# Turning the sums of the unit ahead before, not behind, the unit's own down-projection

**Profiler page.** The page is one execution under the profiler, slowest core; times in us unless marked ns, Lnnn a source line. Parts: engine busy times, 40 slices in busy tenths (PEclk is TensorE's granted clock), DMA queues, the critical chain, the costliest instruction groups (busy, mean ns, idle before and its releaser), DMA issues.

```text
span 416.1 us, 10797 instructions
## 1 busy us (share of the span) xinstructions
PE 336.0 (81%) x3756; PEld 261.2 (63%) x3756; DVE 325.0 (78%) x862; ACT 249.6 (60%) x592; POOL 262.7 (63%) x372
## 2 busy tenths in 40 slices
PE   0599999999989998999865969399899999998300
PEld 0366666676657776777653757288788888996200
DVE  2478998999999999999982978257678887875367
ACT  1257888888847785677563436145566665664280
POOL 3385677767746898687758777204647777777600
PEclk9999999999969997899995969779999999999955
DMA  3979499961000000010101153354367766741397
GB/s 85 283 228 372 146 390 389 389 234 53 15 2 2 30 27 27 14 30 27 30 26 40 51 203 129 89 195 113 94 235 259 257 229 228 269 176 50 100 348 202
DMA packets 40468, 63.13 MB, mean 152 GB/s; under 512 B 5888, under 2 KB 25216, under 8 KB 40416
## 3 DMA queue, kind: packets, MB, share of 16 engines
q1 hardware_dynamic: 34288, 52.81, 36.8%
q0 software_dynamic: 4544, 9.38, 6.8%
q10 hardware_dynamic: 1584, 0.27, 0.4%
HBM read 17.39 MB, written 30.11 MB: 114 GB/s over the span
## 4 chain that ended last, share of the span: by engine, by line
PE 33%; POOL 26%; issue 14%; DVE 12%; ACT 10%; DMA 3%; POOLq 0%; DVEq 0%; SPq 0%; ACTq 0%
POOL token_sums L738 14%; POOL expert_rows L658 8%; PE ps L1315 5%; PE ps L1269 5%; PE ps L1304 3%; PE ps L1334 2%; ACT c_sb L897 2%; PE ps L1325 2%; DVE row_max L1088 2%; DVE x_sb L1222 2%; PE ps L1351 2%; PE ps L1374 2%; PE ps L1375 2%; PE ps L1376 2%; ACT w_hi L840 2%
## 5 line engine op out<-in xcount | busy, mean ns | idle before, releaser
L658 POOL DMA_INDIRECT expert_rows<-c_sb,pos x64 | 63.8, 996 | 17.0 <-issue 17.0
L738 POOL DMA_INDIRECT token_sums<-prob,y_at x40 | 39.5, 987 | 34.5 <-DVE prob L1192 23.3
L1152 DVE TENSOR_TENSOR prob<-ps,probT 128x512 f32<-128x512 f32 x55 | 37.6, 690 | 19.7 <-ACT probT L849 12.8
L849 ACT ACTIVATE probT<-ps 128x512 f32<-128x512 f32 x55 | 32.7, 599 | 32.6 <-PE ps L1376 24.7
L700 POOL TENSOR_TENSOR k_mask<-k_st,head_mask 128x512 f32<-128x512 f32 x32 | 33.5, 1045 | 27.1 <-ACT k_st L813 26.8
L1269 PE MATMUL ps<-k_mask,qT 32*64 32x256 f32 x512 | 45.6, 427 | 5.2 <-DVE prob L1094 4.5
L738 POOL DMA_INDIRECT token_sums<-probT,y_at x38 | 37.9, 998 | 17.5 <-issue 10.4
L1088 DVE TENSOR_REDUCE row_max<-ps 128x16 f32<-128x1024 f32 x32 | 39.1, 1221 | 12.6 <-PE ps L1269 12.3
L856 ACT ACTIVATE h_hi<-prob 128x512 fp32r<-128x512 f32 x55 | 34.5, 629 | 23.1 <-DVE prob L1152 23.1
L1158 DVE TENSOR_TENSOR h_lo<-prob,h_hi 128x512 fp32r<-128x512 f32 x55 | 37.7, 691 | 9.8 <-ACT h_hi L856 7.7
L821 ACT ACTIVATE probT<-ps 128x512 f32<-128x512 f32 x64 | 35.1, 595 | 9.1 <-PE ps L1315 8.9
(11 more groups left out here) (203 smaller groups left out, 971.1 us busy)
## 6 DMA issues: line engine op xcount, KB each, us to landing
expert_rows<-zeros SPq DMA_DIRECT2D x35, 520.0 KB, 5.6
wbuf_hi<-w_hi SPq DMA_DIRECT2D x12, 384.0 KB, 2.7
wbuf_lo<-w_lo SPq DMA_DIRECT2D x12, 384.0 KB, 3.1
c_sb<-expert_rows SPq DMA_DIRECT2D x12, 260.0 KB, 2.7
w_raw<-in_L_ffn_We_dram SPq DMA_DIRECT2D x24, 128.0 KB, 4.6
xT_hi<-w_hi SPq DMA_DIRECT2D x7, 384.0 KB
xT_lo<-w_lo SPq DMA_DIRECT2D x7, 384.0 KB
c_sb<-token_sums SPq DMA_DIRECT2D x8, 256.0 KB, 4.4
```

What stands on the lines that cost most here:

```text
L658: pool.indirect_dma_start(out=xs, out_offset=bass.IndirectOffsetOnAxis(pos[:, k, i:i + 1], 0), in_=c_sb[:, i, :], in_offset=None).then_inc ...
L738: pool.indirect_dma_start(out=ys, out_offset=bass.IndirectOffsetOnAxis(y_at[:, s, k:k + 1], 0), in_=yrows(s)[:, k * D:(k + 1) * D], in_off ...
L1152: dve.tensor_tensor(h[:, q % 2, :], ps[:, up_bank(q, 1), :], act_g[:, q % 2, :], ALU.mult).then_inc(h_done, 1)
```

**Starting point.**

| | us |
|---|---|
| median of 3 runs | 418.51 (418.02 to 419.2) |
| profiled execution | 417.88, span 416.1 |
| TensorE busy | 336.0 (81%) |
| VectorE busy | 325.0 (78%) |
| GpSimd busy | 262.7 (63%) |
| scatters of token sums (line 738), 78 | 77.4 busy |

**Task.**

```python
x = x + tanh(g_xattn[0]) * xattn(ctx_1024, layernorm(x))
xf = layernorm(x).reshape(4096, 128)
gates = sigmoid(xf @ Wg)                       # 8 experts
vals, idx = top_k(gates, 2); vals = vals / vals.sum(-1, keepdims=True)
shared = (silu(xf @ Ws1) * (xf @ Ws3)) @ Ws2   # 128 -> 256 -> 128
routed = sum over the two experts e of vals * (silu(xf @ We1[e]) * (xf @ We3[e])) @ We2[e]
out = x + tanh(g_ffn[0]) * (shared + routed) / 3
```

**Patch.** In unit n, TensorE's `turn_sums(n - 1)` moves ahead of `down(n)`, behind the raising of the next units. VectorE's `add_sums(n - 1)` moves with it, between the multiplications of `hidden` and its splitting of the low parts. Unit 5 (`BEFORE - 1`) keeps its order. No operation is added or taken away. That two shared units run last is the same in both kernels.

```diff
-            def hidden(units):
+            def hidden(units, between):
                 ...
                     dve.tensor_tensor(h[:, q % 2, :], ps[:, up_bank(q, 1), :], act_g[:, q % 2, :],
                                       ALU.mult).then_inc(h_done, 1)
+                between()
                 for q in raised:
                     dve.wait_ge(h_hi_done, q + 1)
                     ...
-                hidden(raised_in(n))
-                if n >= TURN_FROM and n != BEFORE - 1:
-                    add_sums(n - 1)
+                def sums():
+                    if n >= TURN_FROM and n != BEFORE - 1:
+                        add_sums(n - 1)
+
+                hidden(raised_in(n), sums)
                 ...
-            attention_steps(step, lambda: hidden([0]))
+            attention_steps(step, lambda: hidden([0], lambda: None))
                 ...
                 if n != BEFORE - 1:
-                    down(n)
                     if n >= TURN_FROM:
                         turn_sums(n - 1)
+                    down(n)
```

**Outcome.** Run time went down by 0.86%.

| | before | after |
|---|---|---|
| median of 10 runs, us | 418.36 (416.84 to 419.2) | 415.06 (412.11 to 415.75) |
| ratio after to before | | 0.9914, 95% interval 0.989 to 0.9939 |
| profiled execution, us | 417.88, span 416.1 | 415.75, span 413.3 |
| TensorE / VectorE / GpSimd busy, us | 336.0 / 325.0 / 262.7 | 336.9 / 324.3 / 262.3 |

The kernel became faster by 0.9% (0.6 to 1.1%), that is 3.6 us by the ratio (2.6 to 4.6). The work of the engines is the same; it only lies earlier.

A forecast was written before the change was run, and what follows sets the result against it. GpSimd's continuous scatter chain from the first large slot was taken as the bound; the copy's 1.38 us and the small slots' 0.3 us start it about 1.7 us earlier: 418.5 - 1.7 = 416.8 us, range 415.7 to 418.2.

The forecast's parts named there:

- What bounds the stage: Experts' stage: GpSimd issues 64 remaining scatters end to end, one per 1.26 us; only the first large slot's arrival counts.
- the gathers hang behind the last scatter: End of the experts' stage: gathers and final sums wait for the last of GpSimd's scatters.
- The copy ahead of two splits, 1.38 us: First large slot: VectorE's copy starts at about 307.55 us instead of 308.93, 1.38 us earlier.
- The small slots, put at 0.3 us: Small slots ahead: the 0.42 us copy fits VectorE's 0.70 us idle; TensorE nearly full, so only 0.3 us gain.
- TensorE's half: Sums turned before the down-projection are ready when the multiplications end, so VectorE's copy can start then.
- The later low parts: Before the down-projection: low parts come 0.68 us later, which it should not feel, being behind a whole raising.
- The way to a slower kernel that the forecast named: Twelve large units: about 0.45 us exposed in each starves GpSimd, near 421 us; slower by over 0.3% given 0.07.
- 3.3 us of slack at the last slot: Last slot: copy done at 387.59 us waits until 390.91 for GpSimd; 3.3 us of slack cover the shift.

**Why the prediction missed.**

The forecast was 416.8 us, 1.7 us faster, within 415.7 to 418.2. Measured was 415.06, 3.3 us faster by the medians (3.6 by the ratio), below that range. The mechanism was right in the main; one term of the sum was put at a quarter of its size, and a part of the rest stays open. Slots are counted from 0; slots 0 to 6 have 256 rows and are called small, slot 7 is the first large one, of 512.

- **Main cause of the measured gain.** GpSimd scatters the routed sums from the first 512-row slot to the slot before the last with nothing but the 0.30 us of issue between scatters, before and after, and the end hangs on when that chain starts: 309.90 us before, 307.65 after. It starts earlier because VectorE copies the turned sums before it splits off the low parts, not after. With VectorE's order changed alone and TensorE left as it was, the ratio to before was 0.9921 (0.9889 to 0.9954), against 0.9914 for the whole change; with TensorE's order alone 1.0037 (1.0001 to 1.0072), no gain.
- **What bounds the stage: right, with two slips.** The forecast said that only the arrival of the first large slot counts. With the new order in all units behind that slot's copy, and the old order up to it, the ratio was 0.9996 (0.997 to 1.0023). It also said that the gathers hang behind the last scatter; they hang behind those of the slot before the last, in both kernels. And not every scatter takes 1.26 us from start to start: ten before and nine after lasted over 1.05 us instead of 0.96. Neither slip changes the forecast sum. The chain holds only just after the change: at the tenth large slot VectorE's copy, which led its scatter by 0.54 us before, now releases it, so a still earlier start would meet TensorE's pace there (read from the trace, not tried).
- **The copy ahead of two splits, 1.38 us: right in size.** From the turning of slot 9's rows to the copy of the first large slot's sums it took 10.91 us before and 9.51 after, 1.40 less; with the new order only from the unit of that copy on, 1.37 less.
- **The small slots, put at 0.3 us: the step that failed. This term was mis-sized; it measured 1.2 us.** The step read "TensorE is nearly full there". Its matmuls were indeed busy for 8.53 of the 8.73 us from the turning of slot 4's rows to that of slot 7's, but the turnings came 2.80 to 3.12 us apart, and 2.59 to 2.67 after the change: TensorE had been held to VectorE's pace, whose loop over a small slot still had the copy of 0.42 us between the split and the next rows. From the turning of slot 4's rows to that of slot 9's it took 18.96 us before and 17.74 after; with the new order only in the units ahead of the first large copy, 17.73, and that kernel was 1.3 us faster than before (0.1 to 2.5). The Trainium skill ("Perfetto Trace Analysis", "Identifying the Most-Contended Engine") says that matmul occupancy is a poor measure of how close TensorE is to its limit, and names the share of weight loads as one of the measures to use instead. This trace agrees: from slot 4 to slot 7 the weight loads were busy for 7.73 of 8.73 us before (89%, where the matmuls showed 98%) and for 7.76 of 7.85 after (99%), and the stretch became 10% shorter.
- **TensorE's half: credited, and not needed.** The forecast let the sums be turned early so that the copy could follow the multiplications. With VectorE's order changed alone, the copy of the first large slot waited 0.45 us for TensorE and came 0.54 us later than with both halves, counted from the turning of slot 9's rows; the time did not show it (ratio 0.9921 against 0.9914).
- **The later low parts: right that the down-projection does not feel them.** In the trace after, TensorE waited for them once in the whole stage, for 0.33 us at 277.89 us, ahead of the first copy of routed sums; before, it waited twice, for 1.2 us in all. The way to a slower kernel that the forecast named, 421 us by exposed low parts or transposes in each large unit, did not occur: the copies of the first nine large slots came 5.0 us apart in both kernels.
- **3.3 us of slack at the last slot: used up, without cost.** The last copy, instead of moving ahead with the rest, came at 387.49 us (387.17 before), and GpSimd waited 0.43 us for it beyond the issue. The chain of waits does not pass there: the first gathers wait only for the slot before the last. It is luck that the forecast did not pay for this: it took the slack from a copy that stays where it was, and did not ask what could hold that copy back. Ahead of it TensorE was idle for 2.23 us until a load of weights had landed, and its granted clock was 0.54 for the next 3.6 us.

Together the two terms, small slots and first large copy, give 1.22 + 1.40 = 2.6 us, the near end of the interval of the whole change (2.6 to 4.6). With 1.2 us in place of 0.3 the forecast would have been 415.9 us. Whether the time holds more than these two terms is open. In the profiled executions the chain from the first large scatter to the last scatter of the slot before the last took 79.75 us before and 78.84 after, 0.9 less, because fewer scatters in it were longer than 0.96 us. The kernels with VectorE's new order in the large units took 78.8 to 79.2 us for that chain, those with the old order 79.1 to 79.8. That is one execution of each, and the kernel with the new order only behind the first large slot took 79.02 us and was not measurably faster, so such an effect is neither shown nor excluded.

**What to carry to other kernels.**

When an engine's output feeds the stage that bounds the kernel, place it ahead of work that nothing waits for yet; here a copy of 0.4 to 0.7 us overtook splits of 0.7 to 1.5 us for which TensorE did not have to wait even so. Before calling an engine full, measure the distance from one recurring instruction to the next and look for the small waits of the engine that feeds it; the matmuls' busy share of 98% hid a pace set by VectorE. When a change reorders two engines, run each half alone: here VectorE's order carried the gain, and TensorE's, alone, cost 1.5 us (0.0 to 3.0).

**What was not expected of the hardware.**

TensorE ran out of work late in the stage. In the kernel after, it was idle for 2.23 us before the raising of one of the last small slots. The stretches around it (us, busy time and instructions of PE and PEld, which are TensorE's matmuls and weight loads, of DVE, ACT and POOL, which are VectorE, ScalarE and GpSimd, then the granted clock, DMA share, GB/s):

```profile
364.00:368.40 4.40, 4.40 (x36) 3.98 (x34) 3.82 (x11) 2.85 (x7) 3.18 (x5) 1.00 0.88 302
368.40:370.60 2.20, 0.02 (x1) 0.00 (x0) 1.78 (x6) 1.18 (x3) 1.90 (x2) 1.00 0.23 77
370.60:374.20 3.60, 3.55 (x18) 3.58 (x19) 0.16 (x1) 0.60 (x1) 2.68 (x4) 0.54 0.16 55
374.20:380.00 5.80, 5.80 (x39) 5.25 (x39) 3.96 (x7) 3.08 (x7) 4.40 (x5) 0.99 0.13 45
```

Behind the idle stretch the granted clock was 0.54 for 3.6 us, near the lower of its two levels (1.2 of 2.4 GHz), and VectorE, with next to nothing to do (0.16 us busy), waited for the matmuls. This lies ahead of the late last copy. What held TensorE was the low half of that slot's weights, although the row names VectorE (rows from the timelines of SyncE and TensorE; the weights go to the buffer called xT_lo):

```profile
364.89 0.53 SPq L547 DMA_DIRECT2D xT_lo<-w_lo  x1
...
370.65 0.36 PE L1377 MATMUL ps<-xT_hi 128*128 128x256 f32 x1 [2.23 <-DVE y_at L1179]
```

That load landed 5.7 us after its issue, at 370.6, and the matmul began at once. In three other kernels the matmul also began within 0.2 us of the landing: with VectorE's order alone (4.6 us to landing, TensorE idle for 0.46), with the new order from the first large copy on (4.2 us, idle for 0.69), and with the new order behind that copy only (5.9 us, idle for 2.39). Behind the wait of 2.39 us the granted clock was 0.55, again for 3.6 us; behind those of 0.46 and 0.69 us it stayed at 1.00. With VectorE's order alone the last copy came at 383.39 us and led its scatter by 4.26 us, so VectorE's order does not by itself use up that slack; whether this wait and the slow clock behind it are the whole reason was not tried.

GpSimd's scatters of 0.96 us took more than 1.05 us ten times before and nine times after. Each of these nineteen ran while VectorE worked on a split of low parts, but so did 53 scatters of the usual length. What the scatters took over 0.96 us sums up to 2.6 us before and 1.7 after between the first large slot and the last scatter of the slot before the last, the part on which the end waits, and to 2.5 and 2.2 over the whole stage. So up to 0.9 us between these two executions comes from there; why some scatters are longer was not tried.
